# A transformer layer with routed experts: expert numbers packed into words, and routed tiles ahead of the dense groups

## The edit

The expert numbers of six tiles are packed into one word, four bits each, by DVE in `route`; TensorE's queue reads a word for every third pair and takes the numbers out by shift and mask. In `feed_forward`, all routed pairs run first, after the split of the 16 expert weights alone; the shared weights and the output projection's are split during the pairs, as is the norm of dense group 0. Then the eight dense groups run, in another order inside: turning the attention output moves to the group's own start, the last two shared products of a group always move into the next one, and the additions of the gathered rows move ahead of `low_part`, at steps 0 and 2. The 16 scatters that clear the unused slots move from the start of `feed_forward` into the last four steps of attention.

```diff
 NSEL = NT * TOP_K
+PACK = 6
 WCOL = 2 * DC * H + D
...
         rows = keep("rows", [P, NSEL + E], I32)
-        tile_expert = keep("tile_expert", [1, NTILE], I32)
+        tile_expert = keep("tile_expert", [1, NTILE // PACK], I32)
         blank = keep("blank", [P, D])
...
         dve.wait_ge(routing, 31)
-        nc.vector.tensor_scalar(tile_expert[:], reached_n[:], float(E - 1), None, ALU.min)
+        nc.vector.tensor_scalar(reached_n[:], reached_n[:], float(E - 1), None, ALU.min).then_inc(routing, 1)
+        dve.wait_ge(routing, 32)
+        by_word = reached_n[:].rearrange("p (w j) -> p w j", j=PACK)
+        nc.vector.scalar_tensor_tensor(out=word[:], in0=by_word[:, :, PACK - 1], scalar=float(E),
+                                       in1=by_word[:, :, PACK - 2], op0=ALU.mult, op1=ALU.add).then_inc(routing, 1)
+        for j in range(PACK - 3, -1, -1):
+            dve.wait_ge(routing, 33 + PACK - 3 - j)
+            nc.vector.scalar_tensor_tensor(out=word[:], in0=word[:], scalar=float(E), in1=by_word[:, :, j],
+                                           op0=ALU.mult, op1=ALU.add).then_inc(routing, 1)
+        dve.wait_ge(routing, 31 + PACK)
+        nc.vector.tensor_copy(tile_expert[:], word[:])
 
 
 def attention(nc, ctx, wqk, pair_weights, xT, xT_dram, v_all, ident, lam_sum, o_dram,
               late_weights, w_late, wo_late, raw_loaded, wo_loaded, xg, xg_loaded, o_free, x_rows, mean_std,
...
@@ -665,13 +679,13 @@
         step(n + 1, (n + 1) % NB, weights=False, saves=False)
 
         sp.wait_ge(tokens_saved, 16 * (T // P))
+        load_late(0)
+        load_late(1)
+        step(n + 2, (n + 2) % NB, stack_next=False, weights=False, saves=False)
+        load_late(2)
+        load_late(3)
         load_late(4)
         sp.dma_start(wo_late, late_weights[0].rearrange("(c p) n -> p c n", p=P)).then_inc(wo_loaded, 16)
-        load_late(0)
-        step(n + 2, (n + 2) % NB, stack_next=False, weights=False, saves=False)
-        load_late(1)
-        load_late(2)
-        load_late(3)
         step(n + 3, (n + 3) % NB, stack_next=False, weights=False, place=False, saves=False)
 
...
@@ -735,7 +749,12 @@
                 out=slots, out_offset=bass.IndirectOffsetOnAxis(ap=token_rows[:, p, k:k + 1].bitcast(U32), axis=0),
                 in_=token[:, p], in_offset=None).then_inc(scattered[p], 16)
 
-        def step(n, p, adds=True, splits=True, stages=True):
+        def clear_rest(e):
+            pool.indirect_dma_start(
+                out=slots, out_offset=bass.IndirectOffsetOnAxis(ap=rows[:, NSEL + e:NSEL + e + 1].bitcast(U32), axis=0),
+                in_=blank[:], in_offset=None).then_inc(padded, 16)
+
+        def step(n, p, adds=True, splits=True, stages=True, clears=()):
             for c in range(QB):
                 for h in range(2):
...
@@ -749,6 +768,8 @@
                     split_weights(n + 3)
                 if c == 4 and stages:
                     stage_values(n + 2, (p + 2) % NB)
+            for e in clears:
+                clear_rest(e)
 
         split_weights(1)
         split_weights(2)
@@ -759,7 +780,8 @@
             for i in range(NB):
                 step(trip * NB + (1 + i), (1 + i) % NB)
         for n in range(TRIPS * NB + 1, NPAIR):
-            step(n, n % NB, splits=n + 3 < NPAIR, stages=n + 2 < NPAIR)
+            at = (n - TRIPS * NB - 1) * (E // 4)
+            step(n, n % NB, splits=n + 3 < NPAIR, stages=n + 2 < NPAIR, clears=range(at, at + E // 4))
         add_heads(NPAIR - 1, (NPAIR - 1) % NB)
 
     @block.tensor
...
-        sp.dma_start(o_in[:], o_tiles[0]).then_inc(o_loaded, 16)
-        load_residual(0)
-        sp.wait_ge(xg_loaded, 16)
-        load_tokens(1)
-        load_output(1)
-        sp.wait_ge(x_loaded, 16)
-        load_residual(1)
         for p in range(NB):
             sp.wait_ge(scattered[p], 16 * TOP_K * len(range(p, NT, NB)))
         sp.wait_ge(padded, 16 * E)
         for i in range(4):
             load_slots(i)
-        load_output(2)
+        for p in range(NB):
+
+            sp.wait_ge(o_free[p], 16 * (1 + (NPAIR - 1 - p) // NB + 1))
+        load_output(0)
+        load_residual(0)
+        sp.wait_ge(x_loaded, 16)
+        load_residual(1)
+        sp.wait_ge(xg_loaded, 16)
+        load_tokens(1)
         for i in range(NPR):
             if i + 4 < NPR:
                 load_slots(i + 4)
             store_slots(i)
-        for g in range(1, NG):
-            if g + 1 < NG:
+            if i == NORM_AT + 4:
+                load_output(1)
+        for g in range(NG):
+            if g >= 1 and g + 1 < NG:
                 load_tokens(g + 1)
             if g + 2 < NG:
                 load_output(g + 2)
-            store_group(g - 1)
-            if g + 1 < NG:
+            if g >= 1:
+                store_group(g - 1)
+            if g >= 1 and g + 1 < NG:
                 load_residual(g + 1)
         store_group(NG - 1)
...
@@ -1186,10 +1210,6 @@
                         in_offset=bass.IndirectOffsetOnAxis(ap=rows[:, at:at + 1].bitcast(U32), axis=0)
                     ).then_inc(picked_in[u % 2], 16)
 
-        for e in range(E):
-            pool.indirect_dma_start(
-                out=slots, out_offset=bass.IndirectOffsetOnAxis(ap=rows[:, NSEL + e:NSEL + e + 1].bitcast(U32), axis=0),
-                in_=blank[:], in_offset=None).then_inc(padded, 16)
         for p in range(3):
...
@@ -1208,6 +1227,10 @@
                 nc.scalar.activation(w_hi[:, e, 2 * DC * H:], w_raw[:, e, 2 * DC * H:], ACT.Copy,
                                      scale=1.0 / (TOP_K + 1.0)).then_inc(w_rounded, 1)
 
+        def round_last():
+            act.wait_ge(wo_loaded, 16)
+            nc.scalar.activation(wo_hi[:], wo_raw, ACT.Copy).then_inc(wo_rounded, 1)
+
         def square(g):
             act.wait_ge(o_loaded, 16 * (g + 1))
...
@@ -1264,29 +1283,16 @@
         def group(g):
             for e in range(NSH):
                 silu(g, e)
-                if g == 0:
-                    for j in range(NSH * (e + 1), NSH * (e + 2)):
-                        round_weights(j)
+                if e == 1:
+                    round_output(g)
                 high_part(g, e)
-                if g + 1 < NG:
-                    if e == 0:
-                        square(g + 1)
-                    if e == 1:
-                        root(g + 1)
-                    if e == NSH - 1:
-                        round_output(g + 1)
-                if g == 0 and e == 1:
-                    round_output(0)
-
-        round_weights(0)
-        square(0)
-        round_weights(1)
-        round_weights(2)
-        root(0)
-        round_weights(3)
-        act.wait_ge(wo_loaded, 16)
-        nc.scalar.activation(wo_hi[:], wo_raw, ACT.Copy).then_inc(wo_rounded, 1)
-        group(0)
+                if e == 1 and g + 1 < NG:
+                    square(g + 1)
+                if e == 2 and g + 1 < NG:
+                    root(g + 1)
+
+        for e in range(E):
+            round_weights(e)
         round_slots(0)
         round_slots(1)
         silu_slots(0)
@@ -1297,14 +1303,22 @@
             if i + 1 < NPR:
                 silu_slots(i + 1)
             copy_slots(i)
-        for g in range(1, NG):
+            e, rest = divmod(i - SHARED_AT, SHARED_EVERY)
+            if rest == 0 and 0 <= e < NSH:
+                round_weights(E + e)
+            if rest == 0 and e == NSH:
+                round_last()
+            if i == NORM_AT:
+                square(0)
+            if i == NORM_AT + 2:
+                root(0)
+        for g in range(NG):
             group(g)
 
     @block.vector
     def _(dve):
-        def split_weights(j):
-            e = W_ORDER[j]
-            dve.wait_ge(w_rounded, j + 1)
+        def split_weights(e):
+            dve.wait_ge(w_rounded, e + 1)
             if e < E:
                 nc.vector.tensor_tensor(w_lo[:, e], w_raw[:, e], w_hi[:, e].bitcast(F32), ALU.subtract
                                         ).then_inc(w_split, 1)
...
             dve.wait_ge(y_part, NSH * (g + 1))
+            dve.wait_ge(added, (2 * g + 1) * TOP_K * 2)
             nc.vector.tensor_tensor(res[:, g % 2], ps_y[:], res[:, g % 2], ALU.add).then_inc(res_done, 1)
 
         def combine(u):
 
             g, t = u * 2 // GT, u * 2 % GT
             if t == 0:
+                dve.wait_ge(x_loaded, 16 * (g + 1))
+            else:
                 dve.wait_ge(res_done, g + 1)
             dve.wait_ge(picked_in[u % 2], 16 * 2 * TOP_K * (u // 2 + 1))
             for k in range(TOP_K):
...
@@ -1391,34 +1412,20 @@
         def group(g):
             for e in range(NSH):
                 middle(g, e)
-                if g == 0:
-                    for j in range(NSH * (e + 1), NSH * (e + 2)):
-                        split_weights(j)
+                if g >= 1 and e % 2 == 0:
+                    combine((g - 1) * 2 + e // 2)
+                if g >= 1 and e == 1:
+                    residual(g - 1)
+                if e == 1:
```

(90 more changed lines are left out.)

## What the kernel has to compute

```python
xn = layernorm(x)                                        # 4 x 1024 x 256
a = softmax(q1 k1.T) - lam * softmax(q2 k2.T)            # causal, 8 heads
o = rmsnorm(a @ v) * (1 - L_INIT)                        # over slices of a head's width
attn = o @ wo.T
top_w, top_i = top_k(softmax(xn @ w_router), 4); top_w = top_w / sum(top_w)
moe = sum over the 4 chosen e of top_w[e] * (silu(xn @ we1[e]) * (xn @ we3[e])) @ we2[e]
shared = (silu(xn @ ws1) * (xn @ ws3)) @ ws2             # hidden width 512, four blocks of 128
x + attn + shared / 5 + moe * 4 / 5
```

## Baseline

| | us |
|---|---|
| median of 3 runs (lowest, highest) | 1546.18 (1545.22, 1546.37) |
| the profiled execution | 1544.18 |
| its span in the profile | 1542.4 |
| PE busy in the span | 1278.5 (83%) |
| DVE busy | 882.7 (57%) |
| ACT busy | 608.7 (39%) |
| POOL busy | 529.8 (34%) |

### One profiled run, no edit

One profiled execution on the slowest core, in us unless ns is written; L12 is line 12 of the kernel. 1 busy time (PEld: TensorE's weight loads), 2 busy tenths in 40 slices (PEclk: granted clock), 3 DMA queues, 4 the chain that ended last, 5 costly groups with the idle time before them and its releaser, 6 DMA issues.

```text
span 1542.4 us, 26493 instructions
## 1 busy us (share of the span) xinstructions
PE 1278.5 (83%) x6756; PEld 817.2 (53%) x6756; DVE 882.7 (57%) x2306; ACT 608.7 (39%) x1060; POOL 529.8 (34%) x993
## 2 busy tenths in 40 slices
PE   5448998989898989899898999857777777789892
PEld 5324454444444544444444444446666666678782
DVE  7756665656565656556565666374333333367774
ACT  3223434434343344343443434364444444443430
POOL 0012453444443534435344343440000000076665
PEclk9767999999999999999999999979999999999996
DMA  7424534435344353443443535652443433355753
GB/s 230 163 64 124 123 93 103 101 86 126 76 112 100 88 121 82 102 108 85 103 105 85 125 79 147 199 181 76 134 127 125 135 125 125 109 178 185 232 164 110
DMA packets 155771, 190.29 MB, mean 123 GB/s; under 512 B 50192, under 2 KB 111120, under 8 KB 154640
## 3 DMA queue, kind: packets, MB, share of 16 engines
q1 hardware_dynamic: 142608, 153.44, 36.5%
q0 software_dynamic: 13056, 35.67, 7.1%
HBM read 73.43 MB, written 56.62 MB: 84 GB/s over the span
## 4 chain that ended last, share of the span: by engine, by line
PE 66%; issue 11%; DVE 8%; ACT 3%; POOL 2%; DMA 2%; SPq 1%; POOLq 0%; DVEq 0%; ACTq 0%
PE ps_o L836 20%; PE ps_x L795 12%; PE ps_s L819 9%; PE ps_h L1544 8%; PE ps_s L776 6%; PE ps_y L1568 3%; DVE res L1367 3%; PE ps_h L1522 2%; POOL picked L1184 2%; PE ps_s L795 2%; PE ps_y L1494 2%; ACT qk_hi L910 1%; PE ps_c L1556 1%; DVE mid L1343 1%; SPq L595 1%
## 5 line engine op out<-in xcount | busy, mean ns | idle before, releaser
L917 ACT ACTIVATE probs<-ps_s 128x512 f32<-128x512 f32 (+7 forms) x512 | 306.6, 648 | 452.4 <-PE ps_s L819 450.4
L836 PE MATMUL ps_o<-probs,v_ones 128*64 128x512 f32 (+3 forms) x1536 | 340.7, 523 | 5.7 <-POOL probs L705 5.6
L967 DVE CUSTOM_DVE_ANT_0 masked_part<-ps_x,mask 128x384 bf16<-128x384 f32 (+2 forms) x442 | 219.1, 497 | 167.1 <-PE ps_x L795 158.2
L705 POOL TENSOR_SCALAR_AFFINE_SELECT probs<-probs 128x128 f32<-128x128 f32 x512 | 146.5, 291 | 461.4 <-ACT probs L917 455.2
L795 PE MATMUL ps_x<-stack 96*128 96x512 f32 (+1 forms) x632 | 244.1, 406 | 46.8 <-DVE o_b L998 30.2
L795 PEld LDWEIGHTS ps_x<-stack 96*128 96x128 f32 x632 | 118.4, 196 | 269.1 <-DVE part_max L967 132.1
L1184 POOL DMA_INDIRECT picked<-slot_results,rows x128 | 126.6, 989 | 376.8 <-DMA slot_results<-ys 322.3
L819 PE MATMUL ps_s<-stack 97*128 97x512 f32 (+3 forms) x768 | 240.3, 377 | 5.6 <-issue 2.2
L819 PEld LDWEIGHTS ps_s<-stack 97*128 97x128 f32 x768 | 134.1, 196 | 57.9 <-issue 21.2
L970 DVE TENSOR_REDUCE part_max<-ps_x 128x1 f32<-128x512 f32 x190 | 131.0, 690 | 51.1 <-PE ps_x L795 51.1
L1544 PE MATMUL ps_h<-we_hi,xs_hi 128*128 x288 | 88.0, 306 | 77.5 <-issue 77.5
(11 more groups left out here) (188 smaller groups left out, 2175.9 us busy)
## 6 DMA issues: line engine op xcount, KB each, us to landing
stack<-qk_hi SPq DMA_DIRECT2D x256, 128.0 KB, 2.4
xs<-slot_tokens SPq DMA_DIRECT2D x72, 256.0 KB, 2.8
slot_results<-ys SPq DMA_DIRECT2D x72, 256.0 KB, 2.0
stack<-qk_lo SPq DMA_DIRECT2D x128, 128.0 KB, 2.4
xT<-turned SPq DMA_DIRECT2D x8, 1024.0 KB, 5.4
tokens_turned<-xT SPq DMA_DIRECT2D x32, 256.0 KB, 2.8
xg<-tokens_turned SPq DMA_DIRECT2D x8, 1024.0 KB, 7.4
x_in<-in_L_attn_x SPq DMA_DIRECT2D x8, 512.0 KB, 5.3
```

The lines of the kernel that those rows point to most:

```text
L705: pool.affine_select(out=probs[:, at, c * P:(c + 1) * P], in_=probs[:, at, c * P:(c + 1) * P], compare_op=ALU.is_ge, fill=0.0, base=0, pat ...
L836: last = nc.tensor.matmul(ps_o[h * 64:(h + 1) * 64, q0:q1], v_ones[:, p, c, :], probs[:, (2 * c + h) % NP, q0:q1], start=(c == 0), stop=(c ...
L917: nc.scalar.activation(probs[:, s % NP, c * P:S], ps_s[h][:, c * P:S], ACT.Exp, scale=SCALE).then_inc(exped, 1)
L967: nc.vector.tensor_tensor_reduce(masked_part[:, m % 4, 0:width], part, mask[:, GRP - width:GRP], 1.0, -3e38, ALU.add, ALU.max, out).then_i ...
```

## Expected

The prediction took TensorE's queue to bound the routed pairs, with other limits in the other two stages. Its terms, 50 - 5 + 5 + 7 + 15 - 8, made 64 us less: 1482 us, range 1456 to 1510.

## Timing with the edit

Change in run time: -6.1%.

The changed kernel takes 1450.44 us (median of 4 runs, 1449.2 to 1455.13), against 1545.94 us (4 runs, 1545.22 to 1546.37): ratio 0.939, 95% interval 0.9371 to 0.9408. That is 95.5 us less. The prediction was 64 us less, 1482 us, with a range of 1456 to 1510 us: the direction was right, and the size lies outside the range. The profiled executions have spans of 1542.4 and 1447.5 us.

What follows compares the result with a forecast made beforehand.

Steps and rivals of the forecast that it cites:

- Reads: Routed pairs: one read for three pairs instead of six takes a pair from 4.12 to 3.4 us, 50 us less over 72.
- about 0.3 us a pair: Routed pairs: what remains ahead of a pair's first expert product, with fewer reads and added shifts and masks, against 1.06 us.
- The rival that the gap is address arithmetic: Routed pairs: the 1.06 us is not the reads; shifts add 0.4 us a pair, ending near 1555 us; slower had chance 0.04.
- 12 for stalls: Attention's end, in the rival's case: clearing scatters stall it by 12 us.
- Work moved in between the pairs: Routed pairs: the splits and norm work moved in there give back about 5 us.
- Start of the feed-forward part: From the block's start: sixteen splits and the first tile take about 18 us, so the first expert product starts 27 us earlier.
- Dense groups and end together: Dense stage and kernel's end: a returning group costs 22 to 23 us, order inside groups saves 7, the end 15.
- the eighth group: Dense stage: dense group 0, formerly ahead of the routed pairs, returns later and costs some 22 to 23 us.
- may take 1 us off each of seven: Dense stage: the better order inside a group saves 1 us in each of seven groups, 7 us less.
- less 15 at the end: Kernel's last 33 us: gathers one group earlier and one addition ahead of the residual save 15 us.
- Clearing scatters in attention: Attention's last steps: 16 scatters at about 1 us each stand ahead of the diagonal cuts, 8 us more.

## Review

### Why the prediction was too small

The main cause of the measured outcome is the reads of expert numbers in TensorE's queue. A read stops the queue, and PE with it, for about 0.52 us. The kernel before made two for each of 72 routed pairs (1.06 us, 77.5 us in all), the changed one makes one for every third pair. With the packing alone put into the kernel before, the routed stage went from 298.0 to 233.3 us and the kernel from 1547.19 to 1473.88 us; with two reads a pair put back into the changed kernel, the routed stage went from 241.1 to 300.3 us and the kernel from 1450.44 to 1513.58 us.

Term by term, the prediction summed to 64 us less, and the two traces to 95 us less. Of the 31 us between them the reads make 15, the attention loop 13, the dense groups with the end 6, the clears 6 and the start 1; against that stand 3 each for the work moved in between the pairs, attention's last pairs and routing.

- Reads: forecast 50 us less, measured 64.7 us less with the packing alone. The mechanism was right and the size was off. The step that failed was "about 0.3 us a pair" for what remains: one read of 0.52 us for three pairs is 0.17 us each, as half of the 1.06 us for two reads already said, and shifts and masks add no gap at all (0 us ahead of pairs without a read). The pair took 4.14 us, 1.08 of it idle ahead of the product; the other 3.06 us and 13.3 us of such idle time over 72 pairs, 0.18 each, make the 3.24 us measured, where 3.4 was forecast. The rest of the 15 us is rounding of the forecast. The rival that the gap is address arithmetic falls, as the arithmetic is still there where the gap is not. Its price, given as about 1555 us, does not come out of its own terms: 29 us more for shifts, 12 for stalls and 5 for splits, with 5, 7 and 15 less at the start, inside the groups and at the end, add to 1565 us, and without the gain at the end to 1580 us.
- Work moved in between the pairs: forecast 5 us more, measured 7.8 us more (241.1 against 233.3 us). Some 5 us are waits, mainly where a shared weight's split holds up the subtraction that PE's output product waits for; 2.8 us are busy time, most of it at the stage's start at half the clock.
- Start of the feed-forward part: forecast 27 us less. From ACT's first weight rounding to the first expert product it took 44.0 us before and 16.0 us after, 28.0 us less: sixteen splits of 0.87 us and the first tile, as forecast. The moved clears took 2.4 us of it back, so that 25.6 us are left.
- Dense groups and end together: forecast 22 us for the eighth group, less 7 for the order inside, less 15 at the end, so nothing. Measured: 3.8 us more and 9.4 us less, so 5.6 us less. The step that failed was "may take 1 us off each of seven" for the order inside a group: the eight groups take 21.3 us each, where seven took 23.8 us each, 2.5 us off each. Before, POOL's gathers stood 17.9 us between each other, mostly for DVE's additions, and for most of the stage the chain ran through PE, DVE and ACT; now the additions come earlier, the gathers stand 5.0 us, and they are the chain themselves. The 128 of them run in 174.5 us, 180.0 us before, with 0.95 us for most and 0.3 us between them, and they bound the end too, which gained 9.4 us and not 15. With packing alone, in the old order, the dense stage and the end were as before (166.9 and 26.7 us), so this gain belongs to the order.
- Clearing scatters in attention: forecast 8 us more, measured 2.4 us. The step that failed was to add half of POOL's 16 us of scatters to attention's path, where PE's products behind POOL's cuts wait for POOL 5 to 6 us in the whole of attention, before and after. Only the last clears cost something: POOL's last addition of attention starts 1.1 us later behind them, and the feed-forward part's first weight rounding starts 9.7 us after attention's last copy instead of 7.3 us. With the clears back in the feed-forward part attention's last four pairs took 104.1 instead of 104.3 us, and the first expert product came 38.7 instead of 25.6 us after the last copy, so moving them saved 13.1 us there and 11 to 13 us of the whole.
- Not in the sum: attention's last four pairs took 3.2 us more, mainly in one pair where the same 105 matmuls ran 25.2 us at a mean granted clock of 0.88 instead of 22.7 us at 1.00. It is so in the three kernels with the late weight loads in the new order and in none with the old one; that the order brings it about is argued, not tried alone.
- Not in the sum either: the attention loop, 12.8 us less, and routing, 2.7 us more. Without the loop's 12.8 us the time would lie inside the range. The changed route gives DVE six compute instructions more ahead of the loop. At the turns of the loop DVE then starts again about 1.2 us earlier (18.6 us of idle time over eight turns, 28.1 us before), and TensorE loses less of its granted clock behind the wait. Put alone into the kernel before, with nothing reading the words, the same instructions took the kernel from 1547.19 to 1537.92 us.

The Trainium skill, in "Runtime: NRT & Kernel Launch", section "Instruction fetch mechanics", says that instructions are fetched ahead in blocks of 256 and that a taken branch to a target outside the window in store has to wait for a fetch. The traces agree as far as they go: the idle time stands at the loop's turns (2.3 to 3.7 us) and waits for no event, and packets of the kind "instruction" run in it, two at each of the eight turns in the kernel before, and one in each of the five kernels with the packing in `route`, where the other ran some 2.5 us ahead of it. That the instructions ahead of the loop moved a block's bound across the turn would explain this; no run here shows it.

What the new order gives beyond the packing is the difference between 1473.88 us with the packing alone and 1450.44 us: some 22 to 23 us of the 95. Between the two traces it is 20.9 us: 25.6 from the start and 9.3 from the end, against 7.8 between the pairs, 3.3 in attention's last pairs and 3.5 in the dense stage, which has a group more.

### What to carry to other kernels

A value that TensorE's queue reads at run time cost PE 0.52 us here each time, and the idle time is listed as "issue", not as a wait: look for a gap of the same size ahead of the same instruction in each round, and pack the values so that one read serves several rounds. Price what is moved onto an engine by whether anything waits for that engine there: 16 scatters cost 2.4 us in attention, and 13 us more than that at the head of the next stage. And leave room in a range for a long loop of which nothing was changed, if instructions ahead of it are added or removed: here it was worth 8 to 14 us of 1546.

### What the runs showed of the hardware that was not expected

- A read of a word from SBUF by TensorE's queue costs about 0.52 us and two in a row 1.06 us; the shift, the mask and the run-time addresses behind it add no visible time.
- The turn of the attention loop costs DVE 2.3 to 2.6 us of idle time, or 3.4 to 3.7 us, in the same loop, with six more instructions ahead of it or without them. In the shorter turns one packet of instructions runs inside the idle stretch, in the longer ones two. Over nine trips this and what follows it came to 8 to 14 us of the kernel.
- In the attention loop a wait of 3 to 4 us in PE costs more than itself: about 118 matmuls of a pair kept PE busy for 26.8 us at a mean granted clock of 0.94, 28.2 us at 0.89 and 29.4 us at 0.84. How much it costs does not follow from the wait: 3.95 us came with 0.94, 3.97 us with 0.89 and 3.1 us with 0.84. And the granted clock fell to half for 6.9 us in a pair where PE never stood longer than 1.3 us.
